# Second attention: two fp32r parts in place of three bf16 parts, keys of a head in two row groups, three score banks, fillers behind the heads

**Profile.** One profiled execution on the slowest core, in us unless ns is written; L12 is line 12 of the kernel. 1 busy time (PEld: TensorE's weight loads), 2 busy tenths in 40 slices (PEclk: granted clock), 3 DMA queues, 4 the chain that ended last, 5 costly groups with the idle time before them and its releaser, 6 DMA issues.

```text
span 342.4 us, 6250 instructions; the slowest of 8 cores (334.8 to 342.4 us)
## 1 busy us (share of the span) xinstructions
PE 314.4 (92%) x2495; PEld 227.4 (66%) x2495; DVE 206.9 (60%) x412; ACT 185.8 (54%) x335; POOL 71.0 (21%) x73
## 2 busy tenths in 40 slices
PE   6779799999998999998999999999999998769992
PEld 5658788988988988977864444444444444657692
DVE  4634826245255576694359888888888851543456
ACT  1227879289475355346303777777777776023520
POOL 2110501910940016143400000000000031000232
PEclk9788989999999999999999999999999999667998
DMA  6994243000000100009730121112111000000001
GB/s 167 77 184 143 59 158 123 2 0 0 2 0 0 33 0 3 1 2 334 227 129 2 37 67 40 37 38 71 37 38 48 23 3 2 0 2 0 0 2 62
DMA packets 16542, 18.42 MB, mean 54 GB/s; under 512 B 2560, under 2 KB 13952, under 8 KB 16512
## 3 DMA queue, kind: packets, MB, share of 16 engines
q1 hardware_dynamic: 16512, 18.01, 19.7%
HBM read 12.73 MB, written 5.24 MB: 53 GB/s over the span
## 4 chain that ended last, share of the span: by engine, by line
PE 73%; DVE 10%; SPq 5%; ACT 5%; issue 2%; POOL 2%; DMA 2%; ACTq 0%
PE banks L105 13%; PE banks L106 12%; PE banks L107 12%; PE banks L1276 11%; PE banks L1248 8%; PE banks L1265 8%; PE banks L1182 3%; SPq L385 3%; ACT f L514 2%; DMA wg<-in_Ug 2%; DVE maxima L875 2%; DVE x_in L99 1%; POOL vh L478 1%; PE banks L1285 1%; PE banks L1351 1%
## 5 line engine op out<-in xcount | busy, mean ns | idle before, releaser
L645 ACT ACTIVATE probs<-banks 128x512 f32<-128x512 f32 x128 | 75.6, 598 | 44.1 <-PE banks L1265 40.1
L875 DVE TENSOR_REDUCE maxima<-banks 128x1 f32<-128x1024 f32 x64 | 77.9, 1223 | 21.7 <-PE banks L1248 19.9
L1265 PE MATMUL banks<-q_stack,k_stack 98*128 98x512 bf16 x128 | 48.4, 384 | 0.1
L1276 PE MATMUL banks<-probs,vh 128*32 128x128 f32 x1024 | 41.2, 279 | 0.0
L1276 PEld LDWEIGHTS banks<-probs,vh 128*32 128x32 f32 x1024 | 24.1, 109 | 24.3 <-issue 14.2
L1248 PE MATMUL banks<-k_stack,q_stack 96*128 96x512 bf16 x128 | 38.4, 381 | 1.9 <-DVE maxima L875 0.7
L693 DVE TENSOR_TENSOR wide_lo<-f,wide_hi 128x512 fp32r<-128x512 f32 x32 | 22.7, 715 | 23.6 <-ACT wide_hi L507 23.6
L478 POOL COPY vh<-rows_v 128x128 f32<-128x128 f32 x16 | 4.6, 293 | 107.3 <-PE banks L1276 107.3
L1265 PEld LDWEIGHTS banks<-q_stack,k_stack 98*128 98x128 bf16 x128 | 13.1, 103 | 18.2 <-issue 9.2
L514 ACT ACTIVATE f<-banks,b_col 128x512 f32<-128x512 f32 x20 | 13.7, 686 | 20.7 <-PE banks L107 19.7
L507 ACT ACTIVATE wide_hi<-f 128x512 fp32r<-128x512 f32 x32 | 20.3, 634 | 1.0
(11 more groups left out here) (212 smaller groups left out, 703.1 us busy)
## 6 DMA issues: line engine op xcount, KB each, us to landing
k_stack<-k_rows SPq DMA_DIRECT2D x16, 192.0 KB, 2.6
k_rows<-k_parts SPq DMA_DIRECT2D x4, 384.0 KB, 3.3
q_stack<-q_rows SPq DMA_DIRECT2D x16, 96.0 KB, 1.9
x_in<-in_x SPq DMA_DIRECT2D x4, 256.0 KB, 4.7
w_raw<-in_W2T SPq DMA_DIRECT2D x1, 1024.0 KB, 9.3
w_raw<-in_W3T SPq DMA_DIRECT2D x1, 1024.0 KB, 11.6
xT_raw<-in_U SPq DMA_DIRECT2D x1, 1024.0 KB, 6.7
qk<-in_U SPq DMA_DIRECT2D x1, 1024.0 KB, 5.1
```

Source lines behind the costliest of these rows:

```text
L645: act.activation(probs[:, n % (2 * T), :], banks[:, ST + n % 2, :], ACT.Exp).then_inc(exp_done, 1)
L875: dve.tensor_reduce(maxima[:, j % 2, q:q + 1], banks[:, 2 * ((step - 1) % 2):2 * ((step - 1) % 2) + 2, :], AX.XY, ALU.max).then_inc(max_re ...
L1265: pe.matmul(banks[:, ST + n % 2, :], k_stack[0:rows, slot, P * kt:P * kt + P], q_stack[0:rows, slot, :], start=True, stop=True).then_inc(s ...
L1276: mm = pe.matmul(banks[VW * u:VW * u + VW, PV + j % 2, 0:QUARTER], vh[:, j % 2, kt, :], probs[:, (T * j + kt) % (2 * T), QUARTER * u:QUART ...
```

**Timings so far.**

| | us |
|---|---|
| time, median of 3 runs (342.37 to 374.48) | 344.26 |
| the profiled execution | 344.14 |
| its span, the slowest core (core 1; the others 334.8 to 338.9) | 342.4 |
| TensorE busy in the span | 314.4 (92%) |
| VectorE busy | 206.9 (60%) |
| ScalarE busy | 185.8 (54%) |
| VectorE maxima of the score tiles, 64 of 1223 ns | 77.9 |
| ScalarE exponentials, 128 of 598 ns | 75.6 |
| TensorE score matmuls, 128 of 384 ns | 48.4 |
| TensorE matmuls of the score tiles, 128 of 381 ns | 38.4 |

**Reference program.**

```python
x = x + layernorm(attn_block(layernorm(x)))        # first part: one wide head, three linear layers
x = x + layernorm(ffn_block(layernorm(x)))         # second part

def ffn_block(x):                                   # D = 256, 16 heads of 16, 8 experts, the best 2 taken
    xn = layer_norm(x, g1, b1)
    q, k, v = (heads(xn @ W) for W in (Wq, Wk, Wv))
    scores = einsum('bhqd,bhkd->bhqk', q, k) / sqrt(16)
    o = einsum('bhqk,bhkd->bhqd', softmax(scores, axis=-1), v)
    x = x + o.transpose(0, 2, 1, 3).reshape(B, S, D) @ Wo
    xf = layer_norm(x, g2, b2)
    topv, topi = top_k(xf @ Wg, 2)
    cw = sum(one_hot(topi, 8) * softmax(topv))
    return x + sum over experts e of cw[e] * (relu(xf @ W1[e]) @ W2[e])
```

**Patch.** q and k are cut in two fp32r parts, and their stacks hold three positions (48 rows) and two shift rows. The first 512 keys of a head lie in array rows 0 to 49, the last 512 in rows 64 to 113, and the queries and the shift rows are loaded in both row groups; score matmuls alternate between the groups. Scores go to three banks instead of two, the weighed values to one bank instead of two, and the transposed output of a head takes a turn of the banks of the maxima. The last tile of maxima of head j+1 is computed in head j, before the maxima of head j+1 are transposed. Fillers ahead of the heads are 30 instead of 38, and 24 more stand behind the heads.

```diff
-PARTS = 3
-NPOS = 6
+PARTS = 2
+NPOS = 3
 STACK = NPOS * DK
 SHIFT_ROWS = 2
+ROWS = 64
...
-        w2_hi, k_stack = region([("w2_hi", [P, K, HID], F32R)], [("k_stack", [P, SLOTS, S], BF16)])
+        w2_hi, k_stack = region([("w2_hi", [P, K, HID], F32R)], [("k_stack", [P, SLOTS, HALF], F32R)])
...
-                                        [("q_stack", [P, SLOTS, HALF], BF16)])
+                                        [("q_stack", [P, SLOTS, HALF], F32R)])
...
-        ST, PV, LAG = 4, 6, 3
+        ST, ST_BANKS, PV = 4, 3, 7
...
+        def max_bank_turns():
+            yield from (("tile", 0, q) for q in range(TH))
+            yield from (("tile", 1, 0), ("maxima", 0), ("tile", 1, 1), ("tile", 1, 2))
+            for j in range(NH):
+                if j + 1 < NH:
+                    yield "tile", j + 1, TH - 1
+                if j + 2 < NH:
+                    yield "tile", j + 2, 0
+                if j + 1 < NH:
+                    yield "maxima", j + 1
+                if j + 2 < NH:
+                    yield "tile", j + 2, 1
+                if j > 0:
+                    yield "head", j - 1
+                if j + 2 < NH:
+                    yield "tile", j + 2, 2
+            yield "head", NH - 1
+
+        STEP = {turn: n + 1 for n, turn in enumerate(max_bank_turns())}
+
+        def max_bank(step):
+            return 2 * ((step - 1) % 2)
+
+        def key_tile(s):
+            return s // 2 + TH * (s % 2)
+
+        def group_rows(g, many):
+            return slice(ROWS * g, ROWS * g + many)
...
-                own = unit_parts(n)
-                sources = ((own, own[:, 0:2, :], own[:, 0:1, :]) if which else
-                           (own[:, 0:1, :].to_broadcast([P, 3, HALF]), own[:, 1:2, :].to_broadcast([P, 2, HALF]),
-                            own[:, 2:3, :]))
-                sp.wait_ge(part3_done, n + 1)
-                for first, many, src in zip((0, 3, 5), (3, 2, 1), sources):
-                    sp.dma_start((q_dram, k_dram)[which][P * m:P * m + P, first:first + many,
-                                                         HALF * c:HALF * c + HALF], src).then_inc(unit_stored[n], 16)
-
-            def load_stack(stack, rows, sems, j):
-                sp.dma_start(stack[0:STACK, j % SLOTS, :], rows[DK * j:DK * j + DK, :, :]
-                             .rearrange("r a s -> (r a) s")).then_inc(sems[j % SLOTS], 16)
+                own, rows = unit_pair(n).bitcast(F32), slice(P * m, P * m + P)
+                sp.wait_ge(rest_done, n + 1)
+                if which:
+                    sp.dma_start(k_dram[c][rows, 0:2, :], own).then_inc(unit_stored[n], 16)
+                    sp.dma_start(k_dram[c][rows, 2, :], own[:, 0, :]).then_inc(unit_stored[n], 16)
+                else:
+                    sp.dma_start(q_dram[rows, 0:2, :], own[:, 0:1, :].to_broadcast([P, 2, HALF]))\
+                        .then_inc(unit_stored[n], 16)
+                    sp.dma_start(q_dram[rows, 2, :], own[:, 1, :]).then_inc(unit_stored[n], 16)
+
+            def load_keys(j, c):
+                sp.dma_start(k_stack[group_rows(c, STACK), j % SLOTS, :].bitcast(F32), k_dram[c][DK * j:DK * j + DK, :, :]
+                             .rearrange("r a s -> (r a) s")).then_inc(k_loaded[j % SLOTS], 16)
+
+            def load_queries(j):
+                for g in range(2):
+                    sp.dma_start(q_stack[group_rows(g, STACK), j % SLOTS, :].bitcast(F32), q_dram[DK * j:DK * j + DK, :, :]
+                                 .rearrange("r a s -> (r a) s")).then_inc(q_loaded[j % SLOTS], 16)
 
             def load_shift(j):
 
-                sp.wait_ge(max_read, transposed_step(j))
-                for row, src in ((STACK, neg_hi), (STACK + 1, neg_lo)):
-                    sp.dma_start(q_stack[row:row + 1, j % SLOTS, :].rearrange("o (t p) -> o t p", p=P),
-                                 src[:, j % 2, :]).then_inc(shift_loaded[j % SLOTS], 16)
...
+                sp.wait_ge(max_read, STEP["maxima", j])
+                for g in range(2):
+                    for n, src in enumerate((neg_hi, neg_lo)):
+                        row = ROWS * g + STACK + n
+                        sp.dma_start(q_stack[row:row + 1, j % SLOTS, :].bitcast(F32)
+                                     .rearrange("o (t p) -> o t p", p=P), src[:, j % 2, :].bitcast(F32)).then_inc(shift_loaded[j % SLOTS], 16)
...
-            sp.wait_ge(unit_stored[2], 3 * 16)
             sp.wait_ge(tile_ready, CUT_A)
+            sp.wait_ge(unit_stored[2], 2 * 16)
             for j in range(SLOTS):
-                load_stack(q_stack, q_dram, q_loaded, j)
+                load_queries(j)
             store_unit(4)
-            for n in (0, 4):
-                sp.wait_ge(unit_stored[n], 3 * 16)
+            sp.wait_ge(prepared, 3)
+            sp.wait_ge(unit_stored[0], 2 * 16)
             for j in range(SLOTS):
-                load_stack(k_stack, k_dram, k_loaded, j)
+                load_keys(j, 0)
+            sp.wait_ge(unit_stored[4], 2 * 16)
+            for j in range(SLOTS):
+                load_keys(j, 1)
                 if j == 1:
                     store_unit(5)
...
+                    load_queries(j + SLOTS)
+                    for c in range(C):
+                        load_keys(j + SLOTS, c)
...
-            def third_part(n):
-                own = unit_parts(n)
-                pool.wait_ge(part2_done, n + 1)
-                pool.tensor_tensor(own[:, 2, :], rest32[:, n % 2, :], own[:, 1, :], ALU.subtract)\
-                    .then_inc(part3_done, 1)
-
-            for n in range(len(UNITS)):
-                third_part(n)
...
-            def second_part(n):
-                act.wait_ge(rest_done, n + 1)
-                act.activation(unit_parts(n)[:, 1, :], rest32[:, n % 2, :], ACT.Copy).then_inc(part2_done, 1)
...
+                own = unit_pair(n)
+                dve.scalar_tensor_tensor(out=own[:, 1, :], in0=banks[:, bank, :],
+                                         scalar=1.0 if which else DK ** -0.5, in1=own[:, 0, :].bitcast(F32),
                                          op0=ALU.mult, op1=ALU.subtract).then_inc(rest_done, 1)
...
+            tile_maximum(1, 0)
             negated_maxima(0)
-            for q in range(TH):
-                tile_maximum(1, q, TH + 1 + q + 1)
+            tile_maximum(1, 1)
+            tile_maximum(1, 2)
             for j in range(NH):
-                base, more = step_base(j), j + 2 < NH
-                if more:
-                    tile_maximum(j + 2, 0, base + 1)
+                if j + 1 < NH:
+                    tile_maximum(j + 1, TH - 1)
+                if j + 2 < NH:
+                    tile_maximum(j + 2, 0)
                 if j + 1 < NH:
                     negated_maxima(j + 1)
-                if more:
-                    for q in range(1, TH - 1):
-                        tile_maximum(j + 2, q, base + 2 + q)
+                if j + 2 < NH:
+                    tile_maximum(j + 2, 1)
                 if j > 0:
                     divide_head(j - 1)
-                if more:
-                    tile_maximum(j + 2, TH - 1, base + 1 + TH)
+                if j + 2 < NH:
+                    tile_maximum(j + 2, 2)
...
-            FILL_ROWS, FILL_LOADS, FILL_MAXIMA = (8, 3), 38, 3
+            FILL_ROWS, FILL_LOADS, FILL_MAXIMA = (8, 3), 30, 3
...
-                for c in range(C):
-                    mm = pe.matmul(banks[:, 2 * ((step - 1) % 2) + c, :], q_stack[0:STACK, slot, P * q:P * q + P],
-                                   k_stack[0:STACK, slot, HALF * c:HALF * c + HALF], start=True, stop=True)
+                for g in range(2):
+                    rows = group_rows(g, STACK)
+                    mm = pe.matmul(banks[:, max_bank(step) + g, :], q_stack[rows, slot, P * q:P * q + P],
+                                   k_stack[rows, slot, :], start=True, stop=True)
                 mm.then_inc(max_ready, 1)
...
+            def transposed_scores(j, s):
+
+                n, slot, rows, column = T * j + s, j % SLOTS, group_rows(s % 2, STACK + SHIFT_ROWS), P * (s // 2)
+                if s == 0:
+                    pe.wait_ge(shift_loaded[slot], 64 * (j // SLOTS + 1))
+                if n >= ST_BANKS:
+                    pe.wait_ge(exp_done, n - ST_BANKS + 1)
+                pe.matmul(banks[:, ST + n % ST_BANKS, :], k_stack[rows, slot, column:column + P], q_stack[rows, slot, :],
                           start=True, stop=True).then_inc(st_ready, 1)
 
-            def weigh_values(j, kt):
...
+            def weigh_values(j, s):
+
+                pe.wait_ge(exp_done, T * j + s + 1)
+                if s == 0:
                     pe.wait_ge(vh_ready, j + 1)
-                    if j >= 2:
-                        pe.wait_ge(o_divided, j - 1)
+                    if j > 0:
+                        pe.wait_ge(o_copied, j)
                 for u in range(4):
```

(153 more changed lines are left out.)

61 lines of the change are left out of this document (24 added, 37 removed).

**Forecast.** The prediction took the wait for shift rows in the second attention's heads as the limit. Its terms: 344.3 + 11 (heads) - 3 (ahead) - 7 (behind) = 345 us, 8 in 10 between 331 and 356.

**Effect.** The changed kernel took 368.9 us (median of 5 runs, 362.22 to 386.66) against 342.37 us (median of 5 runs, 339.77 to 374.48). The profiled execution took 362.22 us with a span of 360.3 us on the slowest core, and 351.1 to 360.3 us on the eight.

What follows compares the result with a forecast made beforehand.

Steps and rivals of the forecast that it cites:

- The path that ends last at 1.00: Second attention's heads: scores wait for shift rows through maxima, negation, four transfers and landing; 7.4 to 7.8 us per head.
- The ring through the shift rows: Second attention's heads: each awaits shift rows prepared in the head before; 0.7 to 1.1 us more per head, about +10 us.
- The clock while TensorE waits: Second attention's heads: 7.4 to 7.8 us each in the sum, with no term for a falling clock.
- the ways to end clearly slower: Heads: landing 1.9 us, clock falling in shift waits, over 7.8 us each; 356 us. Slower by over 2%: 0.30.
- The fillers behind the heads: Behind the heads: fillers in waits keep the clock up for most of weight product, gate and first expert products; -7 us.
- Ahead of the heads: Before the heads: eight fillers of 0.23 us and one maximum tile go, loads come in time; -3 us.
- The pairs of row groups: Second attention's heads: paired score matmuls relieve TensorE; VectorE would then allow about 6.1 us per head, but another limit was expected.

**Why the prediction was wrong.**

The forecast was 345 us, no change within 2%. Measured was a median of 368.9 us and a ratio to the kernel before of 1.068. What was wrong is the clock in the heads: the forecast took a granted clock of 1.00 there, and it stood at 0.50 for about half of the time. The path that ends last at 1.00 was forecast rightly. Below, a wait is the time that TensorE stands idle ahead of a head until the shift rows have landed, fillers are matmuls whose results nobody reads, and height is the number of array rows that a matmul uses.

**The main cause.** The change halves the array rows that the score matmuls use, from 96 and 98 to 48 and 50, and makes TensorE wait for the shift rows. With both, the granted clock stands at 0.50 for 54 to 85 us of the heads. There a head takes 9.65 us instead of 7.28 at full clock. As an estimate, 84.8 us low on the slowest core are 8.8 such heads, at 2.37 us each 21 us. The heads take 125.6 to 134.5 us, where 105.1 plus fourteen times the longer head (0.56 us) would be 113 us. With full-height fillers in the waits seven of eight cores kept 1.00 all through the heads, which took 116.5 to 116.9 us there, and the profiled execution took 346.1 us, against 362.2 us for the changed kernel's. (The other three executions with fillers took 357.1 to 378.7 us.)

**Height is the decisive part, and it was shown both ways.** The kernel before, with transfers added until TensorE waited 1.45 us per head, held 1.00 from the fourth head to the one before the last (364.6 us). The same program with its score matmuls cut to 48 and 50 rows lost the clock in the first head, behind a wait of 1.0 us, and stayed at 0.50 from there on, 12.02 us per head, without a wait (423.7 us). The changed kernel with full-height score matmuls in fp32r and waits of 1.5 us was low for at most 16.6 us (374.9 us, its score matmuls being slower). With half-height work the waits still matter: with the maxima transposed one tile earlier (wait 0.35 us) the heads ran at 1.00 in long stretches, 6.48 us each; but behind the wait of 1.9 to 2.0 us ahead of the first head the clock fell on all cores, and on seven it came back only after 27 to 58 us. That kernel took 351.9 us. With fillers ahead of the first head as well it took 352.8 us: two cores fell in the first head behind a wait of 0.33 us, and three passed a wait of 1.4 us without a fall. So how long a wait half-height work can stand, and whether it needs one at all to lose the clock, stays open; the half-height matmuls in the old kernel with its own two transfers were not run.

The Trainium skill, "TensorE: Matmul & The Clock Gate", section "HAM oscillation — how this bites in real kernels", describes waits for data that let the clock fall again between bursts of matmuls. The changed kernel agrees (its clock falls behind waits of 1.1 to 2.0 us); the kernel before with waits of 1.45 us at a clock of 1.00 doesn't, so here the measurement decides: the wait is not enough by itself.

**The ring through the shift rows: right in kind, a little too large.** The step said that each head would wait for the shift rows that the head before it prepares, behind two tiles of maxima and four transfers instead of two, and so take 7.4 to 7.8 us. (Its terms add up to 7.4 to 7.9 us, and fourteen times the 0.7 to 1.1 us more that it drew from them are 10 to 15 us, of which it took the least.) At 1.00 it is 7.28 us: 0.78 us to the first reduction, 2.47 for two, the negated maxima ready 3.74 us into the head, four issues 0.62 us apart, and 1.60 us from the start of the last issue to the landing, where up to 2.0 us were allowed. Over fourteen heads that is 8 us of the 26, where I had put 11 with the last ones.

**The clock while TensorE waits: the step that failed.** The sum took 7.4 to 7.8 us for every head, that is, a clock of 1.00 with a wait in each. The fall stood only among the ways to end clearly slower, and there it was priced at heads of a little over 7.8 us and 356 us in all; a head at 0.50 takes 9.65 us, and 54 to 85 us of the heads were like that. I had rows of 0.50 behind the heads before me, and compared only idle time and not how much of the array each matmul would use. TensorE looked fully loaded before (9.91 of 10 us busy) with full-height matmuls; a busy share doesn't tell what is in them.

**The fillers behind the heads: right in kind, too large.** Fillers in the waits behind the heads were to keep the clock up and give 7 us; it is 3.8 us. The clock did stay at 1.00, low time falling from 13.7 to 17.1 us to at most 3.4; but the start of the gate's matmuls moved only from 14.1 to 15.0 us behind the heads to 13.6 to 14.2.

**Ahead of the heads: right in direction.** Eight fillers and one tile of maxima less were to give 3 us; it is 1.8 us. The first tile of maxima comes 3 us earlier (fillers 6.99 us instead of 8.80), but from there to the first head it is 11.4 us instead of 10.1. Two more issues of 0.62 us, which the sum left out here, are as much as that.

**The pairs of row groups: a relief that could not count.** Score matmuls in two row groups were to relieve TensorE. Two score matmuls in different row groups start 0.34 us ahead of the next pair (206.32 to 206.66 us), against 0.44 us for two full-height bf16 ones (226.08 to 226.52 before) and 0.56 us for two full-height fp32r ones. The Trainium skill, "TensorE: Matmul & The Clock Gate", section "Part 3: Packing small matmuls — row/col tiling", gives 3.07 times for four groups; here two groups give 1.65 times (0.56 / 0.34), so the trace agrees in kind. The gain could not count, as the wait for the shift rows and the clock set the time.

**What to carry to other kernels.**

Before you trade full-height matmuls for half-height ones on a kernel that sits at 1.00, look for the waits that the faster order will open: price a head at both clock levels, and read the granted clock of each stretch beside the busy share, which shows 100% at half clock. Trace the ring of waits from one head to the next through every small transfer that a later matmul waits for, and put the reduction that it hangs on first: one swap took a head from 7.28 to 6.48 us. Where a wait can't be removed, fillers of full height in it kept the clock on seven of eight cores in the profiled execution, at 0.2 us per head (7.5 us instead of 7.28).

**What the runs showed of the hardware that was not expected.**

- Halving only the rows of the score matmuls, with columns and format unchanged, took the clock from 1.00 to 0.50 for 178 us and more on end while the records show TensorE busy all the time, behind a wait of 1.0 us; full-height matmuls held 1.00 with waits of 1.45 us.
- The way back is uneven: in the changed kernel with the maxima transposed earlier, behind the fall in the first head, the eight cores stayed low for 3.4 to 58 us with the same instructions and no wait for data.
- Two full-height fp32r matmuls of 512 columns take 0.56 us where each has its own weight load, two bf16 ones with a weight load each 0.44 us.
- Left open: why three of the four executions with fillers took 357.1 to 378.7 us, where in the two longest four of the eight cores took 340.1 to 347.6 us, and whether the overlap of the two row groups helps to hold the clock (the half-height bf16 matmuls without overlap fell for good, the overlapping ones came back).
